# Three stages of a fused attention and feed-forward stack: work moved between VectorE, ScalarE and GpSimd in the ternary stage, GpSimd's key spreading behind the norm in the first attention, and a new step order in the low rank stage

## What was changed

First attention (`heads_attention` with `clip`): GpSimd's key spreading waits for the next row's norm. Ternary stage: the norm goes from VectorE to ScalarE (in two activations with scale and bias), the two Abs passes and five maxima are replaced by one reduction over the absolute values, the hidden rounding goes from VectorE to ScalarE, clipping at 127 is done by a Relu of (MAGIC + 127 - y), so that the second product gets 127 minus the integer, which negated weights and one more matmul per half (`low`, `w2sum`) set right; scale constants are folded; all step lists are in a new order. Low rank stage: two step lists in a new order. Lines that only declare buffers or prepare weights are partly left out.

```diff
@@ -345,6 +345,8 @@
 
             def spread_k(it):
                 pool.wait_ge(k_ready, 2 * it.i + 2)
+                if clip and it.followed(1):
+                    pool.wait_ge(xn_ready, it.i + 2)
                 if it.reused(4):
                     pool.wait_ge(st_ps, 2 * it.i - 6)
                 pool.tensor_tensor(kd[it.at][:], kT[it.p][:].unsqueeze(2).to_broadcast([P, KD, E, SK]),
...
@@ -717,8 +719,8 @@
     hs = [st.sb(f"hs{p}", [P, KH, S + 2]) for p in two]
     y = [st.sb(f"y{p}", [P, KH, S]) for p in range(4)]
     pmax = [st.sb(f"pmax{p}", [P, S]) for p in two]
-    yabs = st.sb("yabs", [P, KH, S])
-    pair, best = ([st.sb(f"{n}{m}", [P, k, S]) for m in two] for n, k in (("pair", 2), ("best", 1)))
+    minus = [st.sb(f"minus{p}", [P, TL]) for p in two]
+    w2sum, low, top = st.sb("w2sum", [P, D], BF16), st.sb("low", [P, P], BF16), st.sb("top", [P, 1])
     qh = [st.sb(f"qh{p}", [P, KH, S], BF16) for p in two]
...
-    QN = 10
-    HQ = 4
+    QN, AINV = 7, 6
+    HQ = 3
+    STEPS = 127.0
     DEPTH = 8
     src_v = src.rearrange("b (t p) d -> b p t d", p=P)
     dst_v = dst.rearrange("b (t p) d -> b p t d", p=P)
@@ -750,7 +753,7 @@
 
             def load(it):
                 if it.reused():
-                    sp.wait_ge(quant, QN * (it.i - 2) + 2)
+                    sp.wait_ge(xn_ready, TL * (it.i - 1))
                 sp.dma_start(xb[it.p][:], src_v[it.i]).then_inc(x_in[it.p], 16)
 
 
-            def spread(out, scale, ready, links, done, used):
-                def step(it):
-                    pool.wait_ge(ready, links * (it.i + 1))
+            def spread(out, scale, ready, links, link, done, used):
+                def step(it):
+                    pool.wait_ge(ready, links * it.i + link)
                     if it.reused():
                         pool.wait_ge(used, it.i - 1)
@@ -797,8 +802,8 @@
                 pool.tensor_tensor(y[it.at][:], y[it.at][:], row2[it.p][:].unsqueeze(1).to_broadcast([P, KH, S]), ALU.mult).then_inc(multiplied, 1)
 
             pipeline(pool, B, DEPTH, [
-                (5, spread(dg2, hscale, hq, HQ, dg2_ready, row2_done)), (5, scale_hidden), (1, roots_of),
-                (2, spread(dg, ainv, quant, QN, dg_ready, row_done))], unroll=4, history=4)
+                (1, roots_of), (5, spread(dg2, hscale, hq, HQ, HQ, dg2_ready, row2_done)),
+                (2, spread(dg, ainv, quant, QN, AINV, dg_ready, row_done)), (5, scale_hidden)], unroll=4, history=4)
 
...
+            dve.wait_ge(w_all, 8)
+            dve.tensor_reduce(wf[:, 0:D], w2q[:].rearrange("p k d -> p d k"), AX.X, ALU.add).then_inc(w_all, 1)
+            dve.wait_ge(w_all, 9)
+            dve.tensor_copy(w2sum[:], wf[:, 0:D]).then_inc(w_all, 1)
 
...
+            def less_mean(it):
+                p = it.p
+                dve.wait_ge(roots, 2 * it.i + 2)
+                dve.scalar_tensor_tensor(minus[p][:], mv[p][:, :, 0], -1.0, rs[p][:, :, 0], ALU.mult, ALU.mult).then_inc(minus_ready, 1)
+
+            def row_max(it):
+                p = it.p
+                dve.wait_ge(xn_ready, TL * (it.i + 1))
+                if it.reused():
+                    dve.wait_ge(dg_ready, it.i - 1)
+                    dve.wait_ge(turned, it.i - 1)
+                c = Chain(dve, quant, it.i, QN)
+                c.add(dve.tensor_reduce(amax[p][:], xn[p][:], AX.X, ALU.max, apply_absolute_value=True))
+
+            def row_step(it):
+                p = it.p
+                c = Chain(dve, quant, it.i, QN, 1)
+                c.wait()
+                c.add(dve.tensor_scalar(amax[p][:], amax[p][:], 1e-5, 1.0 / STEPS, ALU.max, ALU.mult))
+
+            def row_scale(it):
+                p = it.p
+                c = Chain(dve, quant, it.i, QN, 2)
+                c.wait()
+                c.add(dve.reciprocal(ascale[p][:], amax[p][:]))
+                c.wait()
+                for t in range(TL):
+                    c.add(dve.tensor_scalar(xn[p][:, t, :], xn[p][:, t, :], ascale[p][:, t:t + 1], MAGIC, ALU.mult, ALU.add))
+                c.add(dve.tensor_scalar(ainv[p][:], amax[p][:], wmean[:, 0:1], None, ALU.mult))
+
             def quantise(it):
                 p = it.p
-                dve.wait_ge(roots, 2 * it.i + 2)
-                c = Chain(dve, quant, it.i, QN)
-                for ins in normalise(dve, xb[p], mv[p], rs[p][:, :, 0], xn[p]):
-                    c.add(ins)
-                c.wait()
-                c.add(dve.tensor_reduce(amax[p][:], xn[p][:], AX.X, ALU.max, apply_absolute_value=True))
-                c.wait()
-                c.add(dve.tensor_scalar(amax[p][:], amax[p][:], 1e-5, None, ALU.max))
-                c.wait()
-                c.add(dve.reciprocal(ascale[p][:], amax[p][:]))
-                c.wait()
-                c.add(dve.tensor_scalar(ascale[p][:], ascale[p][:], 127.0, None, ALU.mult))
-                c.wait()
-                if it.reused():
-                    dve.wait_ge(dg_ready, it.i - 1)
-                    dve.wait_ge(turned, it.i - 1)
-                for t in range(TL):
-                    c.add(dve.tensor_scalar(xn[p][:, t, :], xn[p][:, t, :], ascale[p][:, t:t + 1], MAGIC, ALU.mult, ALU.add))
-                c.wait()
-                c.add(dve.tensor_scalar(qx[p][:], xn[p][:], MAGIC, 127.0, ALU.subtract, ALU.min))
-                c.add(dve.tensor_scalar(ainv[p][:], amax[p][:], back[:, 0:1], None, ALU.mult))
+                c = Chain(dve, quant, it.i, QN, AINV)
+                c.wait()
+                c.add(dve.tensor_scalar(qx[p][:], xn[p][:], MAGIC, STEPS, ALU.subtract, ALU.min))
 
...
-            def hidden_max(m):
-                def step(it):
-                    dve.wait_ge(abs_ready, UNITS * it.i + m + 1)
-                    c = Chain(dve, maxed, UNITS * it.i + m, 2)
-                    c.add(dve.tensor_tensor(pair[m][:], yabs[:, 4 * m:4 * m + 2, :], yabs[:, 4 * m + 2:4 * m + 4, :], ALU.max))
-                    c.wait()
-                    c.add(dve.tensor_tensor(best[m][:, 0, :], pair[m][:, 0, :], pair[m][:, 1, :], ALU.max))
-                    if m == 1:
-                        c.wait()
-                        if it.reused():
-                            dve.wait_ge(pmax_turned, it.i - 1)
-                        dve.tensor_tensor(pmax[it.p][:], best[0][:, 0, :], best[1][:, 0, :], ALU.max).then_inc(pmax_ready, 1)
-                return step
+            def hidden_max(it):
+                dve.wait_ge(silu_ready, KH * (it.i + 1))
+                if it.reused():
+                    dve.wait_ge(pmax_turned, it.i - 1)
+                dve.tensor_reduce(pmax[it.p][:], y[it.at][:].rearrange("p k s -> p s k"), AX.X, ALU.max, apply_absolute_value=True).then_inc(pmax_ready, 1)
 
             def hidden_scale(it):
                 p = it.p
@@ -886,16 +895,10 @@
                     dve.wait_ge(dg2_ready, it.i - 1)
                 c.add(dve.tensor_reduce(hmax[p][:], aux2[:, 0:S].rearrange("p (t q) -> p t q", t=TL), AX.X, ALU.max))
                 c.wait()
-                c.add(dve.tensor_scalar(hmax[p][:], hmax[p][:], 1e-5, None, ALU.max))
+                c.add(dve.tensor_scalar(hmax[p][:], hmax[p][:], 1e-5, 1.0 / STEPS, ALU.max, ALU.mult))
                 c.wait()
                 c.add(dve.reciprocal(hscale[p][:], hmax[p][:]))
-                dve.tensor_scalar(hinv[it.at][:], hmax[p][:], back[:, 1:2], None, ALU.mult)
-                c.wait()
-                c.add(dve.tensor_scalar(hscale[p][:], hscale[p][:], 127.0, None, ALU.mult))
-
-            def round_hidden(it):
-                dve.wait_ge(multiplied, it.i + 1)
-                dve.tensor_scalar(y[it.at][:], y[it.at][:], MAGIC, MAGIC + 127.0, ALU.add, ALU.min).then_inc(scaled, 1)
+                dve.tensor_scalar(hinv[it.at][:], hmax[p][:], wmean[:, 1:2], None, ALU.mult)
 
             def y_out(it):
                 dve.wait_ge(y_done, it.i + 1)
@@ -908,12 +911,21 @@
                 last.then_inc(y_ready, 1)
 
             pipeline(dve, B, DEPTH, [
-                (4, h_out(0)), (4, h_out(1)), (5, hidden_max(1)), (6, round_hidden), (1, norm_stats), (5, hidden_scale), (4, h_out(2)),
-                (2, quantise), (4, h_out(3)), (7, y_out), (4, hidden_max(0))], unroll=4, history=4)
+                (2, less_mean), (1, norm_stats), (4, h_out(0)), (4, h_out(1)), (5, hidden_max), (2, row_max), (2, row_step), (5, hidden_scale),
+                (4, h_out(2)), (4, h_out(3)), (2, row_scale), (7, y_out), (2, quantise)], unroll=4, history=4)
 
         @block.scalar
         def _(act):
             act.wait_ge(weights, 32)
+            act.wait_ge(consts, MADE + 4)
+
+            def norm(it):
+                p = it.p
+                act.wait_ge(minus_ready, it.i + 1)
+                if it.reused():
+                    act.wait_ge(quant, QN * (it.i - 1))
+                for t in range(TL):
+                    act.activation(xn[p][:, t, :], xb[p][:, t, :], ACT.Identity, bias=minus[p][:, t:t + 1], scale=rs[p][:, t, :]).then_inc(xn_ready, 1)
 
```

(84 more changed lines are left out.)

## The computation

```python
x = x + _L0_xattn_ref(_layernorm(x, axis=-1), ctx_768, ...)   # 16 heads over 120 context positions
x = x + _L0_ffn_ref(_layernorm(x, axis=-1), ...)              # ternary weights, depthwise conv
...
x = x + _L3_ffn_ref(_layernorm(x, axis=-1), ...)              # low rank

def _L0_ffn_ref(x, w1, conv_w, conv_b, w2):
    def act_quant(x):
        scale = 127.0 / jnp.clip(jnp.max(jnp.abs(x), axis=-1, keepdims=True), 1e-05)
        return jnp.clip(jnp.round(x * scale), -128, 127) / scale
    def weight_quant(w):
        scale = 1.0 / jnp.clip(jnp.mean(jnp.abs(w)), 1e-05)
        return jnp.clip(jnp.round(w * scale), -1, 1) / scale
    def bit_linear(x, w):
        xq = x + jax.lax.stop_gradient(act_quant(x) - x)
        wq = w + jax.lax.stop_gradient(weight_quant(w) - w)
        return jnp.einsum('bsd,hd->bsh', xq, wq)
    h = bit_linear(x, w1)                                     # 256 -> 1024
    h = depthwise_conv1d(h.transpose(0, 2, 1), conv_w, conv_b)
    h = jax.nn.silu(h.transpose(0, 2, 1))
    return bit_linear(h, w2)                                  # 1024 -> 256

def _L3_ffn_ref(x, U1, V1, b1, U2, V2, b2):
    P = jnp.einsum('bsd,dr->bsr', x, U1)
    H = jax.nn.gelu(jnp.einsum('bsr,rf->bsf', P, V1) + b1)
    return jnp.einsum('bsr,rd->bsd', jnp.einsum('bsf,fr->bsr', H, U2), V2) + b2
```

## The kernel as it stood

| what | value |
|---|---|
| median of 3 runs (lowest, highest) | 5345.92 us (5342.0, 5346.08) |
| the profiled execution, its span | 5337.01 us, 5335.2 us |
| first attention, 200 to 400 us | PE busy 174.39, DVE 183.10, ACT 99.60, POOL 45.56 us of 200; granted clock 1.00 |
| first attention, one row: start of one first maximum (L423) to the next | 300.75 to 318.80 us |
| first attention, GpSimd: keys spread (L350, L353), residual (L363) of a row | 310.42 to 311.40, 311.48 to 312.47, 312.42 to 313.69 us |
| ternary stage, 700 to 1300 us | PE busy 366.46, DVE 463.51, ACT 239.49, POOL 196.23 us of 600; granted clock 0.82 |
| ternary stage, first and last convolution matmul (L1013) | 674.2 us, 1309.9 us |
| ternary stage, mean ns of VectorE's round (L898), first maxima (L871, L873), norm (L136) | 1219; 686, 425; 404 |
| ternary stage, mean ns of ScalarE's Abs (L948, two a row), hidden integers (L955) | 1059; 1923 |
| a VectorE reduction of similar size elsewhere (L423, 128x1920) | 2155 ns |
| low rank stage, 5150 to 5250 us | PE busy 91.70, DVE 50.67, ACT 42.90, POOL 30.22 us of 100; granted clock 1.00 |
| low rank stage, first and last matmul of L3107 | 5102.6 us, 5321.1 us |

### Its profile

How to read it: one execution, slowest core, us unless ns; L and a number is a source line. 1 busy time by engine, 2 the same in 40 slices (tenths; PEclk the granted TensorE clock), 3 DMA queues, 4 the chain that set the end, 5 groups by cost and what they waited for, 6 DMA issues and landing times. The chain is left out here.

```text
span 5335.2 us, 92076 instructions
## 1 busy us (share of the span) xinstructions
PE 4608.6 (86%) x32476; PEld 3589.8 (67%) x32476; DVE 3361.5 (63%) x9943; ACT 1966.4 (37%) x4118; POOL 1811.2 (34%) x2246
## 2 busy tenths in 40 slices
PE   7888565656989699979998799999999977999978
PEld 5666344434868588866776688888888844778845
DVE  6999677777845333217886477777777753444344
ACT  3444233344434332215554233333333323222234
POOL 2222123333325423225552133333333222555522
PEclk9999878888989899989999899999999988999989
DMA  4666401111632322222221211101011036222233
GB/s 113 146 149 139 113 29 39 40 36 44 181 91 60 51 74 86 66 58 66 73 76 36 74 31 31 35 29 29 29 31 31 25 107 222 82 85 94 74 94 107
DMA packets 329714, 397.17 MB, mean 74 GB/s; under 512 B 66021, under 2 KB 289994, under 8 KB 318506
## 3 DMA queue, kind: packets, MB, share of 16 engines
q1 hardware_dynamic: 315946, 366.04, 24.2%
q0 software_dynamic: 13312, 25.25, 2.0%
HBM read 297.64 MB, written 93.55 MB: 73 GB/s over the span
## 5 line engine op out<-in xcount | busy, mean ns | idle before, releaser
L2528 PE MATMUL fa_h<-fa_xnT,fa_w 128*128 128x256 f32 x2048 | 484.9, 382 | 0.0
L2540 PE MATMUL fa_y<-fa_w,fa_hT 128*128 128x256 f32 x2048 | 462.5, 379 | 0.0
L2540 PEld LDWEIGHTS fa_y<-fa_w,fa_hT 128*128 128x128 f32 x2048 | 386.8, 190 | 65.0 <-issue 14.8
L2528 PEld LDWEIGHTS fa_h<-fa_xnT,fa_w 128*128 128x128 f32 x2048 | 382.2, 190 | 71.1 <-issue 13.2
L1013 PE MATMUL f_c_ps<-f_hs,f_diag 64*64 64x256 f32 x3072 | 229.7, 456 | 219.8 <-DVE f_hs L863 219.8
L2407 ACT ACTIVATE fa_hT<-fa_h,fa_b 128x256 f32<-128x256 f32 x512 | 214.6, 470 | 543.9 <-PE fa_h L2528 481.9
L1013 PEld LDWEIGHTS f_c_ps<-f_hs,f_diag 64*64 64x64 f32 x3072 | 133.1, 164 | 299.9 <-DVE f_hs L863 226.8
L423 DVE TENSOR_REDUCE a_mx<-a_score 128x16 f32<-128x1920 f32 x128 | 275.8, 2155 | 55.0 <-PE a_score L607 55.0
L2914 ACT ACTIVATE m_hT<-m_h,m_b 128x256 f32<-128x256 f32 x256 | 107.3, 470 | 404.0 <-PE m_h L2951 404.0
L1554 PE MATMUL r_h<-r_xnT,r_rw 128*128 128x256 f32 x1024 | 247.1, 390 | 0.7 <-ACT r_xnT L1504 0.7
L940 ACT ACTIVATE f_y<-f_c_ps,f_cbias 128x256 f32<-128x256 f32 x256 | 100.2, 474 | 373.5 <-PE f_c_ps L1013 373.4
(11 more groups left out here) (451 smaller groups left out, 11262.9 us busy)
## 6 DMA issues: line engine op xcount, KB each, us to landing
a_floor<-a_lowest SPq DMA_DIRECT2D x64, 960.0 KB, 8.3
cv_toep<-kernels SPq DMA_DIRECT2D x16, 2048.0 KB, 9.5
x<-a_xo SPq DMA_DIRECT2D x96, 256.0 KB, 4.1
f_xb<-x SPq DMA_DIRECT2D x64, 256.0 KB, 3.0
f_xres<-x SPq DMA_DIRECT2D x64, 256.0 KB, 3.0
a_xb<-x SPq DMA_DIRECT2D x64, 256.0 KB, 3.1
e_w<-in_L_ffn_ew SPq DMA_DIRECT2D x16, 1024.0 KB, 7.4
a_cb<-in_ctx SPq DMA_DIRECT2D x96, 90.0 KB, 1.9
```

Source lines behind the costliest of these rows:

```text
L2528: last = pe.matmul(h_ps[j % 2][:, c, :], w1[:, e, k, f:f + P], xnT[it.p][:, k, :], start=k == 0, stop=k == KD - 1)
L2540: last = pe.matmul(bank[:, t * D:(t + 1) * D], hT[e % 2][:, k, t * P:(t + 1) * P], w2[:, e, k, :], start=k == 0, stop=k == KE - 1)
```

## Measured

Run time went down by 2.9%.

The changed kernel took 5191.64 us (median of 4 runs, 5185.15 to 5196.15) against 5343.96 us before: ratio 0.9713, 95% interval 0.9701 to 0.9726. The profiled execution spans 5192.1 us, 143.1 us less than before.

| stretch, between marks in the trace | before | after | difference |
|---|---|---|---|
| first attention: start to the last issue of the floor's load | 604.8 us | 577.3 us | -27.5 |
| from there to the first convolution matmul (end of the attention, weights prepared) | 69.4 | 76.5 | +7.1 |
| ternary stage: first to last convolution matmul | 635.7 | 472.4 | -163.3 |
| from there to the low rank stage's first product (stages not touched) | 3792.7 | 3796.3 | +3.6 |
| low rank stage: first to last matmul of its first product | 218.5 | 255.5 | +37.0 |

The account below looks back on a forecast made before the run. The prediction took waiting to bound the ternary stage, no engine being full: a chain through VectorE, held by GpSimd's pass. Its sum was 5346 - 150 - 32 - 15 + 3 = about 5152 us, range 5085 to 5235.

Parts of the forecast that it names:

- The ternary stage, forecast 150 us less: Ternary stage: about 4.7 us less a row, 150 us in all, part of it from a higher clock than 0.82.
- the total: Ternary stage: remaining chain of reduction, transpose, scale, diagonal, row, 4.5 us pass and next outputs takes 14.5 to 15.7 us a row.
- the held time: Ternary stage: VectorE operation held 4.48 us under GpSimd's pass, convolution waiting 7.3 us a row; said to leave the convolution's path.
- the single reduction over the absolute values: Ternary stage, VectorE: about 2.3 us, replacing a 1.22 us rounding, 2.6 us of maxima and 0.8 us of norm.
- The part put down to the clock: Ternary stage: an unsized part of the 150 us gain, from a granted clock higher than 0.82.
- The first attention, forecast 32 us less: First attention: freeing two stretched VectorE operations saves 1.8 us of an 18.05 us row, of which 1.0 us counted, 32 us.
- the transfer of the floor: First attention: the floor's transfer, 8.3 us to landing, allows only part of the 1.8 us a row.
- The low rank stage, forecast 15 us less: Low rank stage: 15 us gained because two waits should vanish.
- both waits: Low rank stage: TensorE's 0.6 us a row for a copy behind the sum, and that sum's wait for GpSimd; both vanish.
- Preparing the weights, forecast 3 us more: Weight preparation: preparing the new weight sums costs 3 us.

## Looking back

### Why the prediction was right, and where it missed

The time (5152 us forecast, 5085 to 5235 the range, 5191.64 measured) lay in the range. It is a sum in which one term had the wrong sign: the last stage came out 52 us worse than forecast. That the time stayed inside all the same is luck: the range was 150 us wide, and the largest term came out 13 us better.

**The ternary stage, forecast 150 us less, measured 163 us less (635.7 to 472.4 us from first to last convolution matmul): right, and this is the main cause of the outcome.** A VectorE operation on two values a partition lasted 4.48 us because it stood through GpSimd's 4.50 us pass over 128x2048 values, ahead of the last output that the convolution needed. Moving that output ahead of it in the kernel before, with the work of every engine as it was, took 130 us off the kernel (5210.49 against 5340.87 us) and 122 us off the stretch. It was waiting that went away: TensorE's busy time stayed at 377 us. The new division of work in the old order took 3.8 us off the stretch; it takes only 1.2 us a row off VectorE. The remaining 41 us (513.9 to 472.4) came with both, the new work and the rest of the new order; no run has the whole new order with the old work, so their shares stay open. The Trainium skill, page "SBUF — State Buffer", section "Who interferes with whom", says that GpSimd and VectorE share one pair of ports, that whichever starts first keeps it for a whole instruction, and that a tensor-scalar operation in a two-port mode, or an operation with two inputs in SBUF, can be the loser. This case agrees: a tensor-scalar operation of 0.17 us alone took 4.48 us, and in the changed kernel a two-input one of 0.15 us alone took 4.50 us, both ending as the pass ended.

**How the row came to 14.8 us: the total was forecast (14.5 to 15.7 us), two of its parts were not.** The prediction had the held time leave the convolution's path. Only the hold ahead of the last of VectorE's four outputs to the convolution left it; a new small operation (minus the mean times the root, 128x2 values) is held for 4.50 us ahead of the first of them instead, and the convolution still waits 2.8 us a row. With this operation done before the pass it took 0.15 us, the stretch fell by a further 26.5 us and the kernel took 5159.1 us. And the single reduction over the absolute values, which took the place of five maxima, was sized at 2.3 us, from one of similar size; it takes 3.70 us, so that VectorE lost 1.2 us of work a row and not the forecast 2.3. It differs in two ways from the reduction of the same count in this stage's weight preparation, which took 2.29 us: it reads with a stride of 1,024 bytes, and it makes 256 results out of 8 values each instead of one out of 2048. (It also takes a maximum instead of a sum, but a strided sum in the same grouping took 3.58 us.) No run changes one of the two alone. Reductions that read in order speak against the number of results: 32 values took 0.186 us both as 4 results of 8 values and as 8 results of 4, and 1920 values (read from PSUM) as 16 results took 2.16 us, within 0.01 us of the straight line through 4 values (0.15 us) and 2048 values (2.29 us) with one result each. At the 1.4 us extra spread over 256 results, 16 of them would add 0.09 us. So the stride is the likelier cause, by this estimate. The Trainium skill, page "SBUF — State Buffer", section "Door 1: The DMA port swizzle", says that SBUF is read in lines of 16 bytes and that crossing to a new one each time costs extra; the durations would fit that, but do not prove it. The part put down to the clock was there: granted 0.92 after against 0.82. Of 64 groups of 48 convolution matmuls, 31 took 4.2 us or more before, 29 of them right behind a wait of 7.3 us, and 17 did after, the others 2.8 us; all together took 229.7 us before and 209.9 after, so the clock gave TensorE about 20 us back there. How much of this the stage's time shows, no run tells.

**The first attention, forecast 32 us less, measured 27.5 us less up to the last issue of the floor's load and 24.4 us less up to its last sum: right for its cause, wrong in what limits it.** With GpSimd's key spreading behind the norm the two stretched operations went from 0.99 to 0.18 us and from 1.75 to 0.73 us, and a row from 18.05 to 17.07 us; this wait is the only change in that stage. The prediction held that the transfer of the floor, the lower bound that VectorE's clip takes in, would eat the rest. It did not: in the whole stage VectorE waited for it once, 3.6 us. The clip waits for TensorE's shifted scores instead, 32 times, 24.9 us in all, with TensorE busy 185 of 200 us.

**The low rank stage, forecast 15 us less, measured 37 us more: the step that failed.** The prediction said that with GpSimd's residual and VectorE's sum moved up in their lists both waits would vanish, the sum's for the residual and TensorE's for the copy behind the sum. It looked at these waits and not at what the residual itself waits for. Before, the residual ran late in the slot, when its buffer's store had landed. Put at the head of the list, and with the sum ahead of the norm, it closed a loop: residual, sum, norm, the next load (which waits for the norm), then behind that load in the queue the residual's load and the store, 3.3 us of landing, and the next row's residual, whose buffer this store frees. A turn of the loop took 8.2 us, where a row had taken 6.8. With the lists put back the kernel took 5153.8 us; with four output buffers 5161.6 us, the residual then waiting for its own load; and with the new lists kept but store and residual's load issued ahead of the load that waits for the norm 5130.6 us, with the stretch at 201.6 us, 16.9 us less than before. So the forecast gain of 15 us was there to be had, with the new order of the compute engines and a new order of the transfers together. That the old compute order would have gained nothing from the new transfer order was not run; it is argued from the kernel before, in which no engine waited for a transfer between 5130 and 5300 us, and VectorE's sum waited 1.2 us a row for the residual.

**Preparing the weights, forecast 3 us more, measured 7.1 us more.** The two added operations take 3.58 and 0.29 us, the first again a reduction of 8 values each with a stride. The other 3 us are no work on the weights: they lie at the end of the first attention, where from the last issue of the floor's load to VectorE's last sum 26.5 us passed instead of 23.5. The 3.6 us in stages that nothing touched are not explained; they are 0.1% of those stages.

Sum in spans: -27.5 + 7.1 - 163.3 + 3.6 + 37.0 = -143.1 us.

### What to carry to other kernels

Look in the profile for tiny operations with a mean of microseconds on VectorE: here they stood through a GpSimd pass. What they cost is not their length but what stands behind them in VectorE's list; put everything that feeds TensorE ahead of them. Here that one move was worth 122 us of a stage of 636 us, where the new division of work without it (1.2 us a row less for VectorE) was worth 4 us. And before a small operation is moved, look what will then stand under the pass in its place: here the next small one was held for 4.50 us.

When a step is moved to the front of a list, follow what it waits for through the transfer queue too. That queue is in order like the engines: a store or a load that waits for nothing belongs ahead of one that waits for the step that was moved.

### What the runs showed of the hardware that was not expected

- A VectorE reduction over 2048 float32 values a partition took 3.70 us as 256 groups of 8 values, 1,024 bytes apart, and 2.29 us as one group in order; over bf16, in groups of 8 that lie 512 bytes apart, 3.58 us. So halving the bytes bought almost nothing. Here the difference from 2.29 us goes with the stride rather than with the number of groups, as said above by an estimate.
- The hold between VectorE and GpSimd's pass over 128x2048 values goes both ways: where VectorE's 0.42 us rounding began within 0.03 us of GpSimd's pass, it was the rounding that kept its length, and the pass that took 4.83 us instead of 4.50. By the profile's starts the rounding was 0.02 to 0.03 us the later one, so starts that close do not tell which of the two is held.
- Not every VectorE operation was held under that pass. With the small operation done before the pass, norm statistics that began in the middle of it took 0.41 to 0.43 us, as they do alone; with the last output moved ahead in the kernel before, a reduction of 512 values that overlapped its start took 0.69 us, as it does alone.
